# Expert tiles of a macaron block: gated values kept as high, rest, high in three columns of 64

## The chip, the cores and the metric

The kernel runs on one core of a Trainium2 chip. The metric is the device time of one execution in microseconds (us), lower is better; the median of several runs is compared.

## The reference

Six layers in a row work on an input of 16 x 256 tokens with 128 values each. The change touches only the routed part of the mixture of experts, which occurs twice:

```
logits = x @ router_w.T + expert_bias          # 160 experts
probs = sigmoid(logits)
top_w, top_idx = top_k(probs, 8)               # normalised, times 2.5
h1 = silu(einsum('th,eih->eti', x, w_gate))    # 64 values per token and expert
h1w = h1 * combine.T[:, :, None]
routed = einsum('eti,ehi->th', h1w, w_down)    # back to 128
shared = silu(x @ w_gate_shared.T) @ w_down_shared.T
```

## The kernel before

The kernel is written engine by engine. A table of events (`EVENTS`) gives all engines the same order of stages; the engines meet only at semaphores. The stages are: routing of eight blocks of tokens (with the expert weights brought in beside it), the experts of layer 0, an attention with the second routing in between, the experts again, a second attention with two dense layers.

In an expert stage the tokens lie in `xg`, sorted by expert and padded to 416 tiles of 128 tokens, each tile for one expert. They are worked on in 104 groups of `XG` = 4 tiles, `XGROUPS` in the code; with both stages 208 groups. Numbers are kept as two f16 values, a high part and the rest, so that matmuls in f16 come out nearly as exact as in f32. The weights `wd` for the way back hold the high part of an expert's matrix on partitions 0 to 63 and the rest on 64 to 127.

A group i goes through these steps, each on one engine, each written for a later group than the step after it, so that several groups are under way:

- SyncE brings the tokens, turned, into one of six buffers `xeT` (L449, a DMA that transposes); it issues the one for group i + 6 when the gate matmuls of group i have ended. It also stores finished groups (L453).
- TensorE, `gate(i)`: eight matmuls (L627, L629) into a bank of `e_g`.
- VectorE, `add_low_weights(i)` (L1332): adds the two halves of the result, `hs`. ScalarE, `tanh(i)` (L1003). VectorE, `gated(i)` (L1342): the product `hu` = (tanh + 1) x hs, f32, 4 x 64 columns.
- ScalarE, `high(i)` (L1010): `hu` as f16, written twice side by side, `hh`, 4 x 128 columns. VectorE, `low(i)` (L1350): `hu` minus `hh`, the rest, also written twice side by side, `hl`.
- TensorE, `turn_h(i)` (L641): four transposes of `hh` into a bank of `e_hh`, then four of `hl` into a bank of `e_hl`.
- ScalarE, `copy_high(i)` (L1018), and VectorE, `copy_low(i)` (L1359): both turned parts into `hT`.
- TensorE, `down(i)` (L654): for each tile a matmul with the turned high part and one with the turned rest, added up in a bank of `e_y`. ScalarE, `copy_y(i)` (L1025): the result to `ye`.

TensorE's queue runs, for every i, this:

```python
for i in range(XGROUPS + 5):
    if i < XGROUPS:
        gate(i, to_gate)
    if i >= 5:
        to_down = experts_of(i - 5)
    if 0 <= i - 3 < XGROUPS:
        turn_h(i - 3)
    if i + 1 < XGROUPS:
        to_gate = experts_of(i + 1)
    if i >= 5:
        down(i - 5, to_down)
```

`experts_of` (L613) reads the numbers of four experts from the table `etab` into registers of TensorE's queue; they are the addresses of the weights that the matmuls read. Such a read is a step of the queue itself, as is a step that only waits for semaphores (EVENT_SEMAPHORE in the trace). VectorE's order in round i is L1332 for group i, L1359 for i - 4, L1342 for i - 1, L1350 for i - 2; ScalarE's is L1010 for i - 2, L1018 for i - 4, L1025 for i - 6, L1003 for i.

Of the kernel before, what the change touches and what calls it, by code (L numbers as in the profile page):

```python
# [7 lines left out]
F16 = mybir.dt.float16  # L8
# [6 lines left out]
P = 128  # L15
# [8 lines left out]
EXPERTS, INTER, TOPK = 160, 64, 8  # L24
# [10 lines left out]
XG = 4  # L35
# [193 lines left out]
def build(nc, x, params, params0, params1, consts, consts16, constsb, wgate, wdown, out):  # L229
# [8 lines left out]
    with ExitStack() as ctx:  # L238
# [6 lines left out]
        def carve(area, at, cols, dt=F32):  # L245
            size = 4 if dt in (F32, I32) else 2
            part = area[:, at // 4:at // 4 + cols * size // 4]
            return part if dt == F32 else part.bitcast(dt)
# [25 lines left out]
        arena = sb("arena", [P, 10240])  # L274
# [19 lines left out]
        hs = carve(arena, 36864, 2 * XG * INTER).rearrange("p (i t n) -> p i t n", i=2, t=XG)  # L294
        th = carve(arena, 12288, 2 * XG * INTER).rearrange("p (i t n) -> p i t n", i=2, t=XG)
        hu = carve(arena, 14336, 2 * XG * INTER).rearrange("p (i t n) -> p i t n", i=2, t=XG)
        hh = carve(arena, 16384, 2 * XG * P, F16).rearrange("p (i t c n) -> p i t c n", i=2, t=XG, c=2)
        hl = carve(arena, 18432, 2 * XG * P, F16).rearrange("p (i t c n) -> p i t c n", i=2, t=XG, c=2)
        hT = carve(arena, 20480, 2 * 2 * XG * P, F16).rearrange("p (i h n) -> p i h n", i=2, h=2)
        ye = carve(arena, 24576, YST * XG * D).rearrange("p (i n) -> p i n", i=YST)  # L300

# [29 lines left out]
        e_hh, e_g, e_hl, e_y = bank[0:2], bank[2:4], bank[4:6], bank[6:8]  # L331
# [12 lines left out]
        def c16(name, rows=slice(0, P)):  # L344
            a, w = CONSTS16[name]
            return con16[rows, a:a + w]
# [5 lines left out]
        ident = cc("ident")  # L352
# [180 lines left out]
        def _(pe):  # L533
# [69 lines left out]
            def experts(l):  # L603
                yield 0
                for k in range(2):
                    past = EVENTS.index((("experts", l), 0))
                    done = {stage for stage, _ in EVENTS[:past]}
                    pe.wait_ge(fill_read[k], sum(1 for key, (j, _) in USE.items() if j == k and key[:-1] in done))
                pe.wait_ge(w_done, W_CHUNKS)

                def experts_of(i):
                    tile = i * XG
                    _, values = nc.values_load_multi_w_load_instructions(  # L613
                        etab[tile // P:tile // P + 1, tile % P:tile % P + XG], engines=(mybir.EngineType.PE,),
                        min_val=0, max_val=(EXPERTS - 1) * P,
                        skip_runtime_bounds_check_because="the tile table holds expert numbers only")
                    return values

                def gate(i, experts_in):
                    g = l * XGROUPS + i  # L620
                    pe.wait_ge(xe_in[g % XLD], 16 * (g // XLD + 1))
                    if g >= 2:
                        pe.wait_ge(hs_ready, g - 1)
                    w = wg[:, :, :, :].rearrange("p e h n -> p (e h n)")
                    for t, e in enumerate(experts_in):
                        xh, xl = [xeT[:, g % XLD, h, t * P:(t + 1) * P] for h in range(2)]
                        nc.tensor.matmul(e_g[g % 2][:, t * P:(t + 1) * P], xh, w[:, bass.ds(e, P)], start=(t == 0), stop=False,  # L627
                                         skip_group_check=True)
                        mm = nc.tensor.matmul(e_g[g % 2][:, t * P:t * P + INTER], xl, w[:, bass.ds(e, INTER)], start=False,  # L629
                                              stop=True, skip_group_check=True)  # L630
                    mm.then_inc(hid_full, 1)

                def turn_h(i):
                    g = l * XGROUPS + i
                    for dst, src, made, copied, done in ((e_hh, hh, hh_ready, hTh_ready, hh_turned),
                                                         (e_hl, hl, hl_ready, hTl_ready, hl_turned)):
                        pe.wait_ge(made, g + 1)
                        if g >= 2:
                            pe.wait_ge(copied, g - 1)
                        for t in range(XG):  # L640
                            mm = nc.tensor.transpose(dst[g % 2][:, :].bitcast(F16)[:, t * P:(t + 1) * P],  # L641
                                                     src[:, g % 2, t, :, :].rearrange("p c n -> p (c n)"), c16("ident"))
                        mm.then_inc(done, 1)

                def down(i, experts_in):
                    g = l * XGROUPS + i
                    pe.wait_ge(hTh_ready, g + 1)
                    pe.wait_ge(hTl_ready, g + 1)
                    if g >= 2:
                        pe.wait_ge(ye_ready, g - 1)  # L650
                    w = wd[:, :, :].rearrange("p e n -> p (e n)")
                    for t, e in enumerate(experts_in):
                        for h in range(2):
                            mm = nc.tensor.matmul(e_y[g % 2][:, t * D:(t + 1) * D], hT[:, g % 2, h, t * P:(t + 1) * P],  # L654
                                                  w[:, bass.ds(e, P)], start=(t == 0 and h == 0), stop=(h == 1),
                                                  skip_group_check=True)
                    mm.then_inc(y_full, 1)

                to_gate = experts_of(0)
# [11 lines that stand above are left out]
                pe.wait_ge(ye_ready, (l + 1) * XGROUPS)  # L671
# [267 lines left out]
        def _(act):  # L939
# [55 lines left out]
            def experts(l):  # L995
                yield 0

                def tanh(i):
                    g = l * XGROUPS + i
                    act.wait_ge(hs_ready, g + 1)  # L1000
                    if g >= 2:
                        act.wait_ge(hu_ready, g - 1)
                    nc.scalar.activation(th[:, g % 2, :, :], hs[:, g % 2, :, :], ACT.Tanh, scale=0.5).then_inc(th_ready, 1)  # L1003

                def high(i):
                    g = l * XGROUPS + i
                    act.wait_ge(hu_ready, g + 1)
                    if g >= 2:
                        act.wait_ge(hh_turned, g - 1)
                    nc.scalar.copy(hh[:, g % 2, :, :, :], hu[:, g % 2, :, :].unsqueeze(2)  # L1010
                                   .broadcast_to([P, XG, 2, INTER])).then_inc(hh_ready, 1)

                def copy_high(i):
                    g = l * XGROUPS + i
                    act.wait_ge(hh_turned, g + 1)
                    if g >= 2:
                        act.wait_ge(y_full, g - 1)
                    nc.scalar.copy(hT[:, g % 2, 0, :], e_hh[g % 2][:, :].bitcast(F16)[:, 0:XG * P]).then_inc(hTh_ready, 1)  # L1018

                def copy_y(i):  # L1020
                    g = l * XGROUPS + i
                    act.wait_ge(y_full, g + 1)
                    if g >= YST:
                        act.wait_ge(y_stored[g % YST], 16 * (g // YST))
                    nc.scalar.copy(ye[:, g % YST, :], e_y[g % 2][:, :]).then_inc(ye_ready, 1)  # L1025

                for i in range(XGROUPS + 6):
                    if 0 <= i - 2 < XGROUPS:
                        high(i - 2)
                    if 0 <= i - 4 < XGROUPS:  # L1030
                        copy_high(i - 4)
                    if 0 <= i - 6 < XGROUPS:
                        copy_y(i - 6)
                    if i < XGROUPS:
                        tanh(i)
# [98 lines left out]
        def _(dve):  # L1134
# [187 lines left out]
            def experts(l):  # L1322
# [22 lines left out]
                def low(i):  # L1345
                    g = l * XGROUPS + i
                    dve.wait_ge(hh_ready, g + 1)
                    if g >= 2:
                        dve.wait_ge(hl_turned, g - 1)
                    nc.vector.tensor_tensor(hl[:, g % 2, :, :, :], hu[:, g % 2, :, :].unsqueeze(2)  # L1350
                                            .broadcast_to([P, XG, 2, INTER]), hh[:, g % 2, :, :, :],
                                            ALU.subtract).then_inc(hl_ready, 1)

                def copy_low(i):
# [283 lines left out]
```

## Time and profile before

| | |
|---|---|
| median of 3 runs | 2608.77 us (2602.56 to 2613.29) |
| profiled execution, its time | 2606.46 us |
| its span, first to last instruction | 2604.7 us |
| busy: TensorE, its weight loads | 1677.3 us (64%), 1065.8 us (41%) |
| busy: VectorE, ScalarE, GpSimd | 1634.8 us (63%), 1231.3 us (47%), 1036.1 us (40%) |
| mean granted TensorE clock | 0.813 of full speed |
| expert stages, first gate matmul to last L1025 | 407.5 to 661.2 us, 1527.4 to 1785.9 us |

In the rows below PE is TensorE, PEld its weight loads, PEldq a step of its queue, DVE VectorE, ACT ScalarE, SPq SyncE's queue; L641 is a line of the code. Busy counts the engine's instructions, not the steps of its queue. In a row of the timeline stand start and length in us, engine, line, operation, what is written <- read, shape, how many, and in brackets the idle time ahead of it with the event that the trace takes for its end. All the tiles of the expert stages lie in one memory area, so they all are called `arena` there.

### The profile page before, as it was taken

The numbers are of one execution on the slowest core, as the hardware profiler recorded it, in microseconds if no ns is written. First come the engines' busy times: TensorE is split into PE (matmuls) and PEld (weight loads), VectorE is DVE, ScalarE is ACT, GpSimd is POOL, SyncE is SP. The second block draws the span as 40 slices with busy tenths as digits, with TensorE's granted clock in tenths as the row PEclk, the third lists the DMA queues.
The fourth block names the chain that finished last, engine by engine and source line by source line (L and its number), as shares of the span: only waits on it lengthen the run. The fifth ranks groups of instructions, "written<-read, shape, count | busy, mean of one in ns | idle before, by whom it ended". The sixth has DMA issues, their size and how long they took to land.

```text
span 2604.7 us, 48336 instructions
## 1 busy us (share of the span) xinstructions
PE 1677.3 (64%) x16306; PEld 1065.8 (41%) x16306; DVE 1634.8 (63%) x5099; ACT 1231.3 (47%) x2217; POOL 1036.1 (40%) x1041
## 2 busy tenths in 40 slices
PE   1212115777189887887998237773448888888886
PEld 1111114555134444444554135552225555555554
DVE  5787856878345768668666748773445556555443
ACT  1211115888135544544554048883215556565554
POOL 4777771000666566666134620004664324420000
PEclk9655558999569888888998579997558889898898
DMA  9533219999211111111000169994111101100000
GB/s 376 218 114 127 87 48 175 222 210 216 73 43 45 36 42 44 47 46 45 15 27 33 45 136 218 216 213 125 43 47 31 26 24 33 33 19 6 6 6 9
DMA packets 381003, 229.46 MB, mean 88 GB/s; under 512 B 240736, under 2 KB 355552, under 8 KB 379104
## 3 DMA queue, kind: packets, MB, share of 16 engines
q1 hardware_dynamic: 348000, 159.19, 25.8%
q0 software_dynamic: 32768, 67.17, 8.8%
q8 instruction: 142, 2.33, 0.4%
q14 instruction: 93, 0.76, 0.1%
HBM read 54.29 MB, written 117.44 MB: 66 GB/s over the span
## 4 chain that ended last, share of the span: by engine, by line
PE 38%; DVE 24%; issue 16%; POOL 13%; ACT 7%; DMA 1%; DVEq 0%; SPq 0%; ACTq 0%; POOLq 0%
POOL xg L504 12%; PE bank L654 4%; PE bank L685 3%; DVE nmax L1426 3%; PE two_k L775 3%; PE bank L814 3%; DVE rarea L1284 3%; PE two_q L743 3%; PE two_k L627 2%; PE bank L892 2%; PE bank L904 2%; DVE arena L1359 2%; PE two_q L751 2%; PE two_k L787 2%; POOL yk L521 2%
## 5 line engine op out<-in xcount | busy, mean ns | idle before, releaser
L521 POOL DMA_INDIRECT yk<-yg,idx_all x512 | 491.9, 961 | 696.0 <-DVE xs_all L1392 282.6
L504 POOL DMA_INDIRECT xg<-rarea,idx_all x512 | 527.9, 1031 | 328.0 <-DVE idx_all L1277 174.6
L1426 DVE TENSOR_REDUCE nmax<-two_q 128x4 f32<-128x1024 f32 (+1 forms) x256 | 261.6, 1022 | 261.1 <-PE two_q L751 258.5
L1088 ACT ACTIVATE arena<-two_k 128x1024 f32<-128x1024 f32 (+1 forms) x256 | 220.9, 863 | 259.9 <-PE two_k L793 258.5
L1332 DVE TENSOR_REDUCE arena<-two_k 128x256 f32<-128x512 f32 x208 | 143.7, 691 | 166.8 <-PE two_k L629 166.5
L545 PE MATMUL bank<-con,xn 128*128 128x128 f32 x128 | 28.7, 365 | 314.5 <-ACT xn L964 258.5
L964 ACT ACTIVATE xn<-xs_all,ln 128x128 f32<-128x128 f32 x128 | 52.6, 482 | 282.7 <-DVE ln L1195 282.7
L627 PE MATMUL two_k<-wg,arena 128*128 x832 | 124.7, 231 | 76.7 <-DMA arena<-xg 75.1
L1284 DVE SCALAR_TENSOR_TENSOR rarea<-rarea,s 128x160 bf16<-128x160 f32 x512 | 166.5, 381 | 3.8
L654 PE MATMUL bank<-wd,arena 128*128 x1664 | 135.4, 222 | 49.7 <-DVE arena L1359 33.9
L775 PE MATMUL two_k<-con,alphaI 128*128 128x256 f16 x1024 | 155.4, 302 | 4.5 <-ACT arena L1088 4.5
L685 PE MATMUL bank<-xT,parx 128*128 128x512 f32 x224 | 147.1, 744 | 7.3 <-DVE rarea L1492 4.6
L1010 ACT CAST arena<-arena 128x512 f16<-128x512 f32 x208 | 128.6, 618 | 48.2 <-DVE arena L1342 48.0
L545 PEld LDWEIGHTS bank<-con,xn 128*128 128x128 f32 x128 | 19.1, 183 | 319.9 <-ACT xn L964 235.4
L1003 ACT ACTIVATE arena<-arena 128x256 f32<-128x256 f32 x208 | 86.7, 417 | 129.6 <-DVE arena L1332 121.0
L1080 ACT ACTIVATE arena<-bank,con 128x128 f16<-128x128 f32 x256 | 79.9, 364 | 142.6 <-PE bank L762 141.8
L1350 DVE TENSOR_TENSOR arena<-arena 128x512 f16<-128x512 f32 x208 | 142.0, 683 | 0.0
L654 PEld LDWEIGHTS bank<-wd,arena 128*128 128x128 f16 x1664 | 95.4, 97 | 88.4 <-issue 84.4
L775 PEld LDWEIGHTS two_k<-con,alphaI 128*128 128x128 f16 x1024 | 109.0, 109 | 55.0 <-issue 34.5
L787 PE MATMUL two_k<-arena,con 32*128 32x256 f16 (+2 forms) x1280 | 131.2, 249 | 0.0
L743 PE MATMUL two_q<-con,alphaI 128*128 128x256 f16 x512 | 86.8, 298 | 64.4 <-DVE nmax L1426 64.4
L641 PE MATMUL two_q<-con,arena 128*128 128x128 f16 x832 | 81.1, 220 | 72.1 <-ACT arena L1018 61.3
(171 smaller groups left out, 4029.3 us busy)
## 6 DMA issues: line engine op xcount, KB each, us to landing
yg<-arena SPq DMA_DIRECT2D x208, 256.0 KB, 3.1
xg<-yk SPq DMA_DIRECT2D x52, 512.0 KB, 11.6
arena<-wdown SPq DMA_DIRECT2D x8, 1280.0 KB, 7.2
xg<-rarea,idx_all POOLq DMA_INDIRECT x512
yk<-yg,idx_all POOLq DMA_INDIRECT x512
arena<-wgate SPq DMA_DIRECT2D x4, 1280.0 KB, 15.0
arena<-xg SPq DMA_TRANSPOSE x208, 3.7
xs_all<-x SPq DMA_DIRECT2D x8, 256.0 KB, 8.6
```

Source lines behind the costliest of these rows:

```text
L504: nc.gpsimd.indirect_dma_start(xg, bass.IndirectOffsetOnAxis(idx_all[:, b, c:c + 1], 0), xrow[:, b % 2, t, :], None).then_inc(scattered[b ...
L521: nc.gpsimd.indirect_dma_start(yk[:, n % YBUF, k, :], None, yg, bass.IndirectOffsetOnAxis(idx_all[:, s, c:c + 1], 0)).then_inc(gathered[n ...
L627: nc.tensor.matmul(e_g[g % 2][:, t * P:(t + 1) * P], xh, w[:, bass.ds(e, P)], start=(t == 0), stop=False, skip_group_check=True)
L654: mm = nc.tensor.matmul(e_y[g % 2][:, t * D:(t + 1) * D], hT[:, g % 2, h, t * P:(t + 1) * P], w[:, bass.ds(e, P)], start=(t == 0 and h == ...
L685: nc.tensor.matmul(b_f[k][:, :], wq[:, n * P:(n + 1) * P], mid, start=True, stop=False, skip_group_check=True).then_inc(fill_full[k], 1)
L743: nc.tensor.matmul(b_q[j][:, qt * 256:qt * 256 + keys], lhs, rhs, start=(qt == 0), stop=False, skip_group_check=True)
L775: nc.tensor.matmul(b_k[j][:, kt * SEQ:(kt + 1) * SEQ], alphaI[:, half, h, :], c16("nd")[:, (1 - kt) * P:(3 - kt) * P], start=(kt == 0 and ...
L787: nc.tensor.matmul(b_k[j][:, c:c + nq], c16("ones", rows), nmaxT2[rows, K % 2, q0:q0 + nq], start=False, stop=False, skip_group_check=True)
L1088: nc.scalar.activation(pbuf[:, i:i + 2, 0:COLS[a]], two_k[:, :, 0:COLS[a]], ACT.Exp).then_inc(exp_done, 1)
L1284: ins = nc.vector.scalar_tensor_tensor(out=dump[:, k, :], in0=slot_[:, t, :], scalar=s8[:, t, k:k + 1], in1=probs[:, t, :], op0=ALU.is_equ ...
L1332: nc.vector.tensor_reduce(hs[:, g % 2, :, :], halves.rearrange("p t h n -> p t n h"), AX.X, ALU.add).then_inc(hs_ready, 1)
L1426: nc.vector.tensor_reduce(nmax[:, k % 2, c:c + 64].rearrange("p (j c) -> p j c", j=2)[:, :, 0:QT], two_q[:, :, :].rearrange("p j (t k) -> ...
```

## The change

The gated values of a tile are kept in one place `hhl` as three blocks of 64 columns: high, rest, high. ScalarE writes the blocks 0 and 2 in one operation, VectorE subtracts once and writes block 1. TensorE turns blocks 0 and 1 (high, rest) into `e_hh` and blocks 1 and 2 (rest, high) into `e_hl`. The matmuls of `down` stay as they are: high x high weights + rest x rest weights from the first, rest x high weights + high x rest weights from the second, the same four products as before. Since both turns now read both parts, the waits for `hh_ready` and `hl_ready` stand ahead of the first transposes, and ScalarE waits until both turns have read the buffer.

```diff
-        hh = carve(arena, 16384, 2 * XG * P, F16).rearrange("p (i t c n) -> p i t c n", i=2, t=XG, c=2)
-        hl = carve(arena, 18432, 2 * XG * P, F16).rearrange("p (i t c n) -> p i t c n", i=2, t=XG, c=2)
+        hhl = carve(arena, 16384, 2 * XG * 3 * INTER, F16).rearrange("p (i t c n) -> p i t c n", i=2, t=XG, c=3)
...
                 def turn_h(i):
                     g = l * XGROUPS + i
-                    for dst, src, made, copied, done in ((e_hh, hh, hh_ready, hTh_ready, hh_turned),
-                                                         (e_hl, hl, hl_ready, hTl_ready, hl_turned)):
-                        pe.wait_ge(made, g + 1)
+                    pe.wait_ge(hh_ready, g + 1)
+                    pe.wait_ge(hl_ready, g + 1)
+                    for dst, c, copied, done in ((e_hh, 0, hTh_ready, hh_turned), (e_hl, 1, hTl_ready, hl_turned)):
                         if g >= 2:
                             pe.wait_ge(copied, g - 1)
                         for t in range(XG):
                             mm = nc.tensor.transpose(dst[g % 2][:, :].bitcast(F16)[:, t * P:(t + 1) * P],
-                                                     src[:, g % 2, t, :, :].rearrange("p c n -> p (c n)"), c16("ident"))
+                                                     hhl[:, g % 2, t, c:c + 2, :].rearrange("p c n -> p (c n)"), c16("ident"))
                         mm.then_inc(done, 1)
...
                     act.wait_ge(hu_ready, g + 1)
                     if g >= 2:
-                        act.wait_ge(hh_turned, g - 1)
-                    nc.scalar.copy(hh[:, g % 2, :, :, :], hu[:, g % 2, :, :].unsqueeze(2)
+                        act.wait_ge(hl_turned, g - 1)
+                    nc.scalar.copy(hhl[:, g % 2, :, 0:3:2, :], hu[:, g % 2, :, :].unsqueeze(2)
                                    .broadcast_to([P, XG, 2, INTER])).then_inc(hh_ready, 1)
...
                     dve.wait_ge(hh_ready, g + 1)
                     if g >= 2:
                         dve.wait_ge(hl_turned, g - 1)
-                    nc.vector.tensor_tensor(hl[:, g % 2, :, :, :], hu[:, g % 2, :, :].unsqueeze(2)
-                                            .broadcast_to([P, XG, 2, INTER]), hh[:, g % 2, :, :, :],
+                    nc.vector.tensor_tensor(hhl[:, g % 2, :, 1, :], hu[:, g % 2, :, :], hhl[:, g % 2, :, 0, :],
                                             ALU.subtract).then_inc(hl_ready, 1)
```

The order of the instructions stays; what moves is the waits. On TensorE's queue, in the middle of an expert stage, before the change (two_q is the bank of `e_hh`, the bank of the next row that of `e_hl`; the names in brackets are semaphores, hTh_ready and hTl_ready those of the copies L1018 and L1359 that free a bank):

```order
L613 TENSOR_LOAD etab
L641 MATMUL two_q<-con,arena 128x128 [waits hTh_ready,hh_ready]
L641 MATMUL two_q<-con,arena 128x128 x3
L641 MATMUL bank<-con,arena 128x128 [waits hTl_ready,hl_ready]
L641 MATMUL bank<-con,arena 128x128 x3
L613 TENSOR_LOAD etab
L654 ISA [waits ye_ready,hTl_ready,hTh_ready]
```

and with the change:

```order
L613 TENSOR_LOAD etab
L641 MATMUL two_q<-con,arena 128x128 [waits hTh_ready,hl_ready,hh_ready]
L641 MATMUL two_q<-con,arena 128x128 x3
L641 MATMUL bank<-con,arena 128x128 [waits hTl_ready]
L641 MATMUL bank<-con,arena 128x128 x3
L613 TENSOR_LOAD etab
L654 ISA [waits ye_ready,hTl_ready,hTh_ready]
```

The wait for hl_ready has moved from the fifth transpose to the first; the fifth has one wait left.

On ScalarE at the start of an expert stage, the copy `high`, as a difference:

```order
-L1010 CAST arena<-arena 128x512 [waits hh_turned,hu_ready]
+L1010 CAST arena<-arena 128x4x2x64 [waits hl_turned,hu_ready]
 L1018 COPY arena<-two_q 128x512 [waits hh_turned]
 L1003 ACTIVATE arena<-arena 128x256 [waits hu_ready,hs_ready]
-L1010 CAST arena<-arena 128x512 [waits hh_turned,hu_ready]
+L1010 CAST arena<-arena 128x4x2x64 [waits hl_turned,hu_ready]
```

The copy stands where it stood and writes as many columns; it waits for the second turn of two groups before in place of the first.

## Rows read from the trace of the kernel before

**Rows 1.** Busy us of PE, PEld, DVE, ACT, POOL in one stretch; clock; DMA

```profile
422.00:642.00 220.00, 166.43 (x2184) 125.91 (x2182) 177.73 (x365) 185.56 (x364) 0.00 (x0) 0.99 1.11 220
```

**Rows 2.** Waits in 422 to 642 us: in total, times, longest

```profile
DVE arena L1332 <- PE two_k L629: 42.1, 89, 1.1
...
PE bank L654 <- DVE arena L1359: 15.7, 41, 0.6
```

**Rows 3.** Timeline, TensorE, two groups: start, length, then instruction [idle before <-releaser]

```profile
634.97 0.23 PE L627 MATMUL two_k<-wg,arena 128*128 x1
...
635.84 0.38 PE L641 MATMUL two_q<-con,arena 128*128 128x128 f16 x4 [0.26 <-ACT arena L1018]
...
636.05 0.39 PE L641 MATMUL bank<-con,arena 128*128 128x128 f16 x4
...
637.00 0.70 PE L654 MATMUL bank<-wd,arena 128*128 x8 [0.56 <-DVE arena L1359]
...
637.64 0.23 PE L627 MATMUL two_k<-wg,arena 128*128 x1
...
638.86 0.38 PE L641 MATMUL two_q<-con,arena 128*128 128x128 f16 x4 [0.62 <-ACT arena L1018]
...
640.16 0.23 PE L627 MATMUL two_k<-wg,arena 128*128 x1
```

**Rows 4.** Line L613 in those groups: ns min/median/max, first and last start

```profile
L613 PEldq TENSOR_LOAD <-etab x1: 329/329/329, 635.3 to 635.3; - x1
L613 PEldq TENSOR_LOAD <-etab x1: 763/763/763, 636.0 to 636.0; - x1
L613 PEldq TENSOR_LOAD <-etab x1: 655/655/655, 638.0 to 638.0; - x1
L613 PEldq TENSOR_LOAD <-etab x1: 329/329/329, 639.0 to 639.0; - x1
```

**Rows 5.** Line L613 in a third group

```profile
L613 PEldq TENSOR_LOAD <-etab x2: 332/334/335, 459.2 to 459.9; - x2
```

**Rows 6.** Timeline, TensorE, that group's gate and the next

```profile
458.86 0.23 PE L627 MATMUL two_k<-wg,arena 128*128 x1
...
461.04 0.23 PE L627 MATMUL two_k<-wg,arena 128*128 x1
```

**Rows 7.** Timeline, the other engines beside rows 3

```profile
635.61 1.28 SPq L449 DMA_TRANSPOSE arena<-xg  x1
...
636.88 0.68 DVE L1350 TENSOR_TENSOR arena<-arena 128x512 f16<-128x512 f32 x1
...
637.00 0.62 ACT L1010 CAST arena<-arena 128x512 f16<-128x512 f32 x1 [0.25 <-DVE arena L1342]
...
638.27 1.23 SPq L449 DMA_TRANSPOSE arena<-xg  x1
...
638.27 0.69 DVE L1332 TENSOR_REDUCE arena<-two_k 128x256 f32<-128x512 f32 x1 [0.71 <-PE two_k L629]
```

**Rows 8.** Groups by line, VectorE: count, busy us, mean ns, idle before

```profile
L1350 DVE TENSOR_TENSOR arena<-arena 128x512 f16<-128x512 f32 x208 | 142.0, 683 | 0.0
...
L1342 DVE SCALAR_TENSOR_TENSOR arena<-arena 128x256 f32<-128x256 f32 x208 | 86.2, 414 | 0.0
```

**Rows 9.** Groups by line, ScalarE

```profile
L957 ACT CAST arena<-arena 128x2560 f16<-128x2560 f32 x8 | 18.5, 2317 | 80.6 <-DVE wd L1170 80.6
...
L952 ACT CAST wg<-arena 128x2560 f16<-128x2560 f32 x4 | 9.2, 2318 | 21.5 <-DMA arena<-wgate 21.5
```

**Rows 10.** Steps of TensorE's queue: whole span, then one turn near 1533 us

```profile
L639 PEldq EVENT_SEMAPHORE  x412: 51/51/51, 416.1 to 1781.9; - x138
L650 PEldq EVENT_SEMAPHORE  x206: 51/51/51, 421.6 to 1784.3; - x103
L639 PEldq EVENT_SEMAPHORE  x2: 51/51/51, 1533.1 to 1533.2; - x2
L613 PEldq TENSOR_LOAD <-etab x1: 333/333/333, 1533.4 to 1533.4; - x1
```

## The prediction

> **What bounds the kernel now.** The change touches only the two stretches in which the expert tiles are computed, so I read those. First the busy time of the engines in the first of them, from 422 to 642 us [rows 1]: a group of four tiles has 24 matmuls, so 2184 of them are 91 groups in 220 us, 2.42 us a group. No engine is full: ScalarE 185.56 us (0.84), VectorE 177.73 (0.81), TensorE 166.43 (0.76), at a granted clock of 0.99 of 2.4 GHz. So something that is not counted as busy sets the pace. Next the waits [rows 2]: VectorE stands still 89 times, once a group and 42.1 us in all, until the gate matmuls (L629) have ended. VectorE waits for TensorE, hardly the other way round.
>
> What TensorE waits for is seen in its own order of work [rows 3]. From 634.97 to 637.64 and to 640.16 it does two groups: gate matmuls (first L627 row), transposes (L641), down matmuls (L654), next gate. Before the transposes and before the down matmuls its queue reads four expert numbers into registers (L613, a sequencer step that counts as idle) [rows 4]. The read at 635.3 takes 0.329 us and the transposes follow at 635.84; the one at 638.0 takes 0.655 and they follow at 638.86, 0.2 us after its end. The second read at 636.0 takes 0.763, ends at 636.76, and the down matmuls come at 637.00; the one at 639.0 takes 0.329. Each time the work restarts about 0.2 us behind the end of a read. The trace writes these pauses down to ACT L1018 or DVE L1359, the last semaphore event that it saw; but down(i-5) needs the copy that VectorE made one round earlier, so it is not that copy that ends the wait. A group in which both reads are short [rows 5] takes 461.04 - 458.86 = 2.18 us [rows 6]; the two above, with one long read each, take 2.67 and 2.52. The mean of 2.42 lies between them. **TensorE's instruction queue sets the pace**, and reads that are stretched from 0.33 to 0.65 or 0.76 us set its scatter. The long second read lies beside a transposing DMA that SyncE issues at 635.61 [rows 7]; that this stretches it is my reading.
>
> **The change, part by part.**
> *VectorE's subtraction* (L1350) writes 256 columns instead of 512. It takes 683 ns now [rows 8]; the nearest row is the 128x256 operation of L1342 with 414 ns, so 0.27 us less, 208 times: 56 us of VectorE's busy time. On the path: nothing. It ends at 637.56, and VectorE then stands idle for 0.71 us until the gate at 638.27 [rows 7]; a longer idle time is all that comes of it. Were that cover gone, VectorE's own 177.73/91 = 1.95 us a group would be the pace, under every group measured.
>
> *ScalarE's high copy* (L1010) still writes 512 columns, now in runs of 64 with a gap of 64 between two. L952 writes 64-column runs with such gaps and takes 2318 ns, L957 writes the same 2560 columns without gaps in 2317 [rows 9]: 0.
>
> *The moved waits.* The first four transposes now wait for the subtraction too. That ended at 637.56, and its group is turned at 638.86 [rows 3, 7]: 1.3 us to spare, 0.27 more after the change. Behind them in the queue stand the second read and the down matmuls, and nothing of it is late. The high copy waits for all eight transposes of two groups before, not four: they ended at 636.05 + 0.39 = 636.44, and the copy at 637.00 waits for the gated product (L1342) anyway [rows 7]: 0.5 us to spare. Only the first groups of a stretch, where the pipeline fills, wait for the subtraction itself; they gain or lose some tenths of a us. SyncE's and GpSimd's queues keep every DMA.
>
> *The removed queue step.* A matmul carries one wait; the others stand ahead of it in a step of their own on TensorE's queue. There are 412 at L639 now, two in each turn but the first two [rows 10]. L650, which has three waits in all, has one step per group, so a step takes two waits: the first transposes with their three waits need one step, the fifth with its one wait needs none. That leaves 208 of the 412 (the first two turns, which have none, get one each), 204 fewer. That step stands ahead of the second read, in the queue that sets the pace, so the read begins earlier by its price. Below, the price is its recorded 51 ns. Above: two such steps and the read after them begin at 1533.1, 1533.2 and 1533.4, 0.15 us a step, but that spacing also holds the queueing of four transposes, which stays [rows 10]. I take **0.10 us**, between the two; 204 x 0.10 = 20.4 us if each read ends earlier by as much as it begins.
>
> Not each will. A second read that is held up by something outside ends when that lets go, and then beginning earlier wins nothing. TensorE's idle time ahead of the down matmuls is 15.7 us [rows 2]; a fully stretched read leaves 0.56 [rows 3], so that is 28 of 89 groups, a third. I take the gain in the other two thirds: 204 x 2/3 x 0.10 = **14 us**. With 51 ns it is 7, with 0.15 us in all groups 31.
>
> The sum against the profiled execution: 2606.46 - 14 = 2592.5 (its span is 2604.7, and 1.8 lie around it). The median of the runs, 2608.77, is 2.3 above it, so the forecast is **2595 us**.
>
> **A rule against this.** ScalarE is the fullest engine of the stretch, 0.84, and its work stays as it is [rows 1]; were it the one that binds, at 185.56/91 = 2.04 us a group, the change would give nothing: 2608.8. The Trainium skill (Perfetto Trace Analysis, Identifying the Most-Contended Engine) says so: find the bottleneck by occupancy and improve that engine first. The trace does not bear it out: 2.04 is under the 2.18 of the fastest group shown, and TensorE restarts behind its reads [rows 3, 4, 6].
>
> **The rivals.**
> *Nothing comes of it* (2608.8): the step was hidden, or what goes is given back in longer reads, or ScalarE binds (0.02 of the chance). For it: stretched reads make up the mean's 2.42 - 2.18 = 0.24 us a group [rows 1, 6], more than the change wins. Against it: the restart 0.2 us behind a read, whether that was long or short. Chance 0.10.
>
> *VectorE is on the path after all.* The shorter subtraction would then give its whole 0.27 us: 208 x 0.269 = 56, so 2553. For it: the waits name DVE L1359 ahead of the down matmuls. Against it: VectorE's 89 waits for the gate [rows 2]. Chance 0.05.
>
> *Slower: reads that now run into the DMA.* The second read that began at 639.0, 0.7 us behind SyncE's issue at 638.27, stayed short; the one at 636.0, 0.4 behind the issue at 635.61, did not [rows 4, 7]. The change moves the former to 0.6 behind. If stretching reaches that far, the groups with a long first read, which I put at a third (68), get a second long one: 68 x (0.76 - 0.33) = 29 us, less the 14 won: 15 slower, 2624. It decides from the point where half of these groups are hit; below it the 14 us win. Chance 0.07.
>
> **How the numbers follow.** The forecast's own case, a gain between 7 and 31 us, has 0.78. 0.5% of this kernel, about what a measurement can tell from no change, is 13 us, and the 14 lie on that line: 0.43 of it I count as faster, 0.35 as the same. With the VectorE rival, faster is 0.48; with the case of nothing, the same is 0.45; slower 0.07. The range runs from 2608.8 - 31 = 2578 to no gain, plus 2 us of the runs' scatter, 2611; outside lie the VectorE rival, the slower one and some scatter, under 0.2.
>
> **What would show it.** In the changed kernel's profile: L1350 at about 415 ns with VectorE's idle time ahead of L1332 longer by the difference; L1010 still near 618; half of the steps at L639; a group with two short reads 2.08 instead of 2.18 us from gate to gate, the shortening between the transposes and the down matmuls. The forecast is wrong if such a group still takes 2.18 (the step was hidden), if L1332 begins later than the gate's end (VectorE binds), if the transposes wait for L1350, or if more than half of the reads are long.

## The result, and the profile after

The changed kernel takes **2565.24 us** (median of 4 runs, 2559.72 to 2567.54) against 2609.11 us of the kernel before, measured beside it: ratio 0.9831, 95% interval 0.9805 to 0.9857, 44 us faster. The forecast was 2595 us, the range 2578 to 2611: the direction is right, the gain is three times the forecast and outside the range.

The span of the profiled execution fell from 2604.7 to 2563.3 us. The expert stages again, with the columns of [rows 1]; 2352 matmuls are 98 groups in 220 us, 2.24 us a group instead of 2.42:

```profile
422.00:642.00 220.00, 179.76 (x2352) 135.41 (x2350) 166.77 (x391) 186.08 (x394) 0.00 (x0) 0.99 1.18 232
```

In the order of [rows 1]: TensorE 179.76 us, more by the groups it does more; VectorE 166.77 (177.73 before), less by the shorter subtraction; ScalarE 186.08 (185.56 before). The clock is the same 0.99. The waits of the same stretch, as [rows 2]:

```profile
DVE arena L1332 <- PE two_k L629: 46.5, 93, 1.7
...
ACT arena L1025 <- DMA yg<-arena: 23.6, 28, 1.5
...
PE bank L654 <- DVE arena L1358: 3.1, 9, 0.6
...
PE two_q L641 <- DVE arena L1350: 0.3, 1, 0.3
```

VectorE still waits for the gate in nearly every group. TensorE's idle time ahead of the down matmuls, by the row that names VectorE's copy, fell from 15.7 to 3.1 us (41 times to 9); the transposes wait for the moved subtraction once, 0.3 us. New is ScalarE's wait for finished stores (L1025), 23.6 us. The groups by line answer to [rows 8, 9]:

```profile
L1350 DVE TENSOR_TENSOR arena<-arena 128x256 f16<-128x256 f32 x208 | 87.2, 419 | 1.2 <-PE bank L641 0.2
...
L1010 ACT CAST arena<-arena 128x512 f16<-128x512 f32 x208 | 128.6, 618 | 27.9 <-DVE arena L1342 26.5
```

The subtraction takes 419 ns (683 before), ScalarE's copy with gaps 618. And the steps of TensorE's queue, as [rows 10]:

```profile
L639 PEldq EVENT_SEMAPHORE  x206: 51/51/641, 414.8 to 1737.0; - x103
...
L613 PEldq TENSOR_LOAD <-etab x416: 325/331/892, 370.9 to 1739.1; - x139
```

206 steps at L639 instead of 412 (the two at the first turns stand at L636). A group with two short reads, as [rows 5, 6], from TensorE's timeline:

```profile
555.34 0.23 PE L627 MATMUL two_k<-wg,arena 128*128 x1
...
557.44 0.23 PE L627 MATMUL two_k<-wg,arena 128*128 x1
```

and its reads:

```profile
L613 PEldq TENSOR_LOAD <-etab x2: 329/330/332, 555.7 to 556.3; - x2
```

From gate to gate 2.10 us; the prediction had 2.08 in place of 2.18.

To see where the time went I took groups 8 to 98 of both stages apart in every kernel's trace: the time from a group's first gate matmul to the next group's, the sum of the two register reads (L613) that begin in it, and the rest, which is the difference. "Long" counts reads over 0.36 us among the 360 reads of these groups.

| kernel | median us | us a group | reads | rest | long |
|---|---|---|---|---|---|
| before | 2609.11 | 2.444 | 0.851 | 1.593 | 134 |
| after | 2565.24 | 2.224 | 0.751 | 1.473 | 73 |
| e1 waits only | 2567.01 | 2.218 | 0.728 | 1.490 | 59 |
| e2 step back | 2604.96 | 2.463 | 0.869 | 1.594 | 144 |
| e6 before, DMA later | 2589.50 | 2.348 | 0.754 | 1.593 | 66 |
| e5 after, DMA later | 2566.24 | 2.248 | 0.770 | 1.479 | 84 |
| e8 stores by GpSimd | 2586.01 | 2.389 | 0.923 | 1.467 | 192 |
| e9 e8, DMA later | 2612.23 | 2.521 | 1.054 | 1.466 | 178 |
| e10 e8, store at gate's start | 2576.51 | 2.284 | 0.815 | 1.469 | 129 |
| e12 before, store first | 2576.77 | 2.293 | 0.698 | 1.595 | 31 |
| e13 after, store first | 2562.30 | 2.209 | 0.732 | 1.476 | 60 |
| e3 after, two waits less | 2558.66 | 2.188 | 0.766 | 1.422 | 92 |
| e4 after, three waits less | 2543.45 | 2.184 | 0.809 | 1.376 | 126 |
| e11 e10 and e4 | 2555.02 | 2.199 | 0.932 | 1.266 | 158 |

The gain is two terms of about the same size: the rest fell by 0.120 us a group (208 x 0.120 = 25 us) and the reads by 0.100 us (21 us), together 46, against 44 us between the medians and 41 between the two profiled executions. The parts are those of the profiled execution, which can lie some us off the median of its kernel (e8's 10 us and e6's 9 above it, e12's 7 below).

The two reads of a group did not change alike. Of the 180 second reads, those ahead of the down matmuls, 70 were long before and 16 are now; of the 180 first ones, 64 and 57. In the mean a second read fell from 0.431 to 0.356 us, a first one from 0.420 to 0.395: three quarters of the term of the reads are the second ones.

The medians of the experiments stand against the kernel before of their own session, 2603 to 2607 us.

### The profile page after: what moved, and what is told of

Its sections match the earlier page's. It is cut to its first block, busy times and chain, and to the rows that moved or that the text cites. A ratio compares the mean times of both kernels' runs of the same rounds, so it can differ in the third digit from the quotient of the medians.

```text
span 2563.3 us, 48132 instructions
## 1 busy us (share of the span) xinstructions
PE 1672.1 (65%) x16306; PEld 1065.5 (42%) x16306; DVE 1583.9 (62%) x5099; ACT 1207.9 (47%) x2217; POOL 1039.5 (41%) x1041
## 4 chain that ended last, share of the span: by engine, by line
PE 38%; DVE 23%; issue 15%; POOL 14%; ACT 7%; DMA 2%; SPq 1%; DVEq 0%; ACTq 0%; POOLq 0%
POOL xg L504 12%; PE bank L654 3%; PE bank L685 3%; DVE nmax L1425 3%; PE bank L814 3%; PE two_k L775 3%; DVE rarea L1284 3%; PE two_q L743 3%; PE bank L892 2%; PE two_k L627 2%; PE bank L904 2%; PE two_q L751 2%; PE two_k L787 2%; POOL yk L521 2%; PE two_q L641 2%
## 5 line engine op out<-in xcount | busy, mean ns | idle before, releaser
L1332 DVE TENSOR_REDUCE arena<-two_k 128x256 f32<-128x512 f32 x208 | 143.9, 692 | 173.4 <-PE two_k L629 172.1
L1025 ACT COPY arena<-bank 128x512 f32<-128x512 f32 x208 | 123.0, 592 | 29.7 <-DMA yg<-arena 27.2
L627 PEld LDWEIGHTS two_k<-wg,arena 128*128 128x128 f16 x832 | 81.8, 98 | 104.3 <-issue 82.5
```

The costliest lines, as they stand in the source:

```text
L1332: nc.vector.tensor_reduce(hs[:, g % 2, :, :], halves.rearrange("p t h n -> p t n h"), AX.X, ALU.add).then_inc(hs_ready, 1)
```

## The experiments

### Which part of the change won the time

**e1** is the kernel before with TensorE's waits as in the changed one; the two buffers and the subtraction of 512 columns stay.

```diff
                 def turn_h(i):
+                    pe.wait_ge(hh_ready, g + 1)
+                    pe.wait_ge(hl_ready, g + 1)
                     for dst, src, made, copied, done in ((e_hh, hh, hh_ready, hTh_ready, hh_turned),
                                                          (e_hl, hl, hl_ready, hTl_ready, hl_turned)):
-                        pe.wait_ge(made, g + 1)
```

> The kernel before with one edit: the waits for hh_ready and hl_ready both stand ahead of the first transposes; the copies stay doubled, the subtraction stays 512 columns wide. Theory (the removed queue step): the whole gain is here, a ratio near 0.983 (about 2565 us), the part of a group that is not register reads 1.47 us in place of 1.59, 208 steps at L639. Rival (VectorE's shorter subtraction was on the path): no change, 2609 us. A split between the two would show as a ratio between 0.985 and 0.998.

Measured: 2567.01 us, ratio 0.9841 (0.9793 to 0.9889). That is the changed kernel's ratio within the interval, with half of the steps of TensorE's queue and VectorE's subtraction as long as before:

```profile
L640 PEldq EVENT_SEMAPHORE  x206: 51/51/779, 415.3 to 1740.5; - x103
...
L1351 DVE TENSOR_TENSOR arena<-arena 128x512 f16<-128x512 f32 x208 | 142.7, 686 | 0.8
```

So the 51 us that VectorE's busy time lost (1634.8 to 1583.9 over the span) bought nothing that can be measured (the interval reaches 12 us to either side; the groups take 2.218 and 2.224 us); the moved waits alone make the gain.

**e2** is the changed kernel with the step put back:

```diff
                     for dst, c, copied, done in ((e_hh, 0, hTh_ready, hh_turned), (e_hl, 1, hTl_ready, hl_turned)):
+                        if c == 1:
+                            pe.wait_ge(hl_ready, g + 1)
```

> The changed kernel with one edit: the fifth transpose waits for hl_ready once more, which is already fulfilled, so that the queue step ahead of it is there again; the subtraction stays 256 columns wide (about 419 ns). Theory: the gain is gone, a ratio near 1.00 (about 2609 us), 1.59 us a group outside the reads, over 400 steps at L639. Rival (the subtraction): still about 2565 us.

Measured: 2604.96 us, ratio 0.9996 (0.9975 to 1.0018). The steps are back:

```profile
L641 PEldq EVENT_SEMAPHORE  x412: 51/51/529, 415.2 to 1784.6; - x138
```

The whole gain is gone, and the reads are long again too (144 of 360). The one buffer `hhl`, the short subtraction and the place of the first waits are all still there: one wait instruction a group decides some 40 us. Both terms hang on it.

### The term of the reads

The step comes out in the rest. Why do the reads get shorter? In the kernel before, SyncE waits for the gate in most groups: in [rows 7] its DMA at 638.27 begins with VectorE's L1332, at the gate's end, and in groups 8 to 98 so do 128 of its 181 transposing DMAs, within 0.1 us. In the changed kernel 3 of 181 do. SyncE's timeline there:

```profile
563.01 1.46 SPq L449 DMA_TRANSPOSE arena<-xg  x1
564.51 1.26 SPq L453 DMA_DIRECT2D yg<-arena  x1
565.82 1.40 SPq L449 DMA_TRANSPOSE arena<-xg  x1
567.27 0.57 SPq L453 DMA_DIRECT2D yg<-arena  x1
567.89 1.67 SPq L449 DMA_TRANSPOSE arena<-xg  x1
569.61 0.57 SPq L453 DMA_DIRECT2D yg<-arena  x1
```

and the gate's ends beside it, by VectorE's L1332:

```profile
564.74 0.69 DVE L1332 TENSOR_REDUCE arena<-two_k 128x256 f32<-128x512 f32 x1 [0.54 <-PE two_k L629]
...
566.83 0.69 DVE L1332 TENSOR_REDUCE arena<-two_k 128x256 f32<-128x512 f32 x1 [0.41 <-PE two_k L629]
...
569.18 0.69 DVE L1332 TENSOR_REDUCE arena<-two_k 128x256 f32<-128x512 f32 x1 [0.30 <-PE two_k L629]
```

SyncE issues one DMA behind the other with 0.04 or 0.05 us between them and no tie to the gate: a load and a store together cost it some 2.0 us (1.30 + 0.57 and the gaps), more where an issue is held up, 2.13 in the mean, and the group now takes 2.22. So it runs behind, and its issues no longer stand where they stood. For the stores: before, 149 of 179 ended their issue between some 0.2 us ahead of a gate's start and 0.9 us behind it; now 36 of 177 do, and 141 end later, up to 2.2 us behind. e6 tests the place of SyncE's issues without touching the step.

**e6** is the kernel before, with the issue of the transposing DMA moved to the end of the transposes (some 1.1 us later by the trace, in the median of groups 8 to 98):

```diff
                         if g >= XLD:
                             sp.wait_ge(hid_full, g - XLD + 1)
+                        if i >= XLD + 3:
+                            sp.wait_ge(hl_turned, g - XLD - 3 + 1)
                         sp.dma_start_transpose(xeT[:, g % XLD, :, :], xg_load[i]).then_inc(xe_in[g % XLD], 16)
```

> The kernel before with one edit on SyncE: the transposing DMA that was issued at the end of a group's gate matmuls also waits for the end of the transposes of that round, about 0.9 us later. Theory (register reads are stretched where they lie beside the issue of that DMA, so their share falls when it is issued at another time): reads 0.68 us a group in place of 0.85, 1.59 outside them, 208 x 0.17 = 35 us, about 2573 us. Rival (the reads are stretched by something else, or by the DMA's traffic at any time): reads stay near 0.85 us a group, 2609 us.

Measured: 2589.50 us, ratio 0.9925 (0.9902 to 0.9947), between the two. The table explains it: the reads fall from 0.851 to 0.754 us, as in the changed kernel, and the rest stays at 1.593. That is the second term alone, 18 us. **e5**, the same wait in the changed kernel:

> The changed kernel, but SyncE's transposing DMA of a group also waits for the end of the transposes that follow the gate it waits for (as in e6). In the changed kernel SyncE's queue already runs behind: none of its transposing DMAs begins at the end of a gate. Theory (the gain is a shorter queue step in every group, some 24 us, plus some 20 us of shorter register reads because the DMA's issue is no longer tied to the gate's end): the wait changes nothing that matters, 2565 us within 6, reads at L613 as short as in the changed kernel. Rival (the removed step lets the reads lie better against the DMA, so that its place decides): 2580 or more, or under 2550.

Measured: 2566.24 us, ratio 0.9839 (0.9823 to 0.9856), as the theory had it.

### What stretches a read: not the transposing DMA

**e8** takes the stores from SyncE, which then has room and waits for the gate again:

```diff
 # SyncE
-                    if i >= XAHEAD:
-                        g = l * XGROUPS + i - XAHEAD
-                        sp.wait_ge(ye_ready, g + 1)
-                        sp.dma_start(yg_store[i - XAHEAD], ye[:, g % YST, :].rearrange("p (t d) -> p t d", t=XG)
-                                     ).then_inc(y_stored[g % YST], 16)
...
 # GpSimd
+            def experts(l):
+                yield 0
+                for i in range(XGROUPS):
+                    g = l * XGROUPS + i
+                    pool.wait_ge(ye_ready, g + 1)
+                    nc.gpsimd.dma_start(yg_store[i], ye[:, g % YST, :].rearrange("p (t d) -> p t d", t=XG)
+                                        ).then_inc(y_stored[g % YST], 16)
```

> The changed kernel with the expert stages' stores issued by GpSimd's queue, which is idle there, instead of SyncE's. SyncE is left with one transposing DMA a group, some 1.3 us, and so waits for the gate again: its issue comes at once behind the end of each gate. Theory (the issue at the end of the gate stretches the register reads): more than a third of the reads at L613 are long again, 0.1 us a group comes back, 208 groups: 2585 us. Rival 1 (the reads are shorter in the changed kernel for another reason): 2565 us with reads as there. Rival 2 (SyncE's full queue is what sets the pace of the changed kernel): under 2550 us.

Measured: 2586.01 us, ratio 0.9917 (0.9901 to 0.9934), to the microsecond what the theory said, with 192 long reads. **e9** adds the later issue of e6 to it:

> As e8 (stores by GpSimd), and SyncE's transposing DMA also waits for the end of the transposes. Only the place of the DMA's issue differs from e8. Theory: the reads are short again and the kernel is faster than e8 by some 20 us, at 2565 us or a little under, since SyncE's queue has room. Rival (the place of the issue doesn't matter): the same time as e8 within 5 us.

Measured: 2612.23 us, ratio 1.0029 (1.0015 to 1.0044). The theory wanted 20 us less than e8 and got 26 more; the reads grew to 1.054 us. So e8's hit had the wrong reason behind it: a later issue of the transposing DMA doesn't make the reads short. It has a say all the same, since nothing else differs from e8: there are fewer long reads, 178, but they take 0.73 us in the mean instead of 0.57. What makes a read long shows when the reads are set against the stores. In the kernel before, SyncE's timeline around [rows 3, 4, 7]:

```profile
634.36 1.18 SPq L453 DMA_DIRECT2D yg<-arena  x1
635.61 1.28 SPq L449 DMA_TRANSPOSE arena<-xg  x1
636.93 0.57 SPq L453 DMA_DIRECT2D yg<-arena  x1
```

The store's issue ends at 634.36 + 1.18 = 635.54 and the next one's at 637.50. Of the four reads in [rows 4], the one at 636.0, 0.46 us behind the first, takes 763 ns and the one at 638.0, 0.5 us behind the second, 655; those at 635.3 and 639.0 (1.5 us behind) take 329. Over the 356 reads of both stages that I set against the stores: of 146 that begin 0.3 to 1.1 us behind the end of a store's issue 123 are long, of the other 210 only 13. In the changed kernel only 75 reads begin there (67 long; 8 of the other 281 are). In e8 221 do (178 long), in e9 174 (165 long). It is the stores that moved out of the reads' way, not the reads alone: of the 180 second reads before 71 begin in that stretch, and if each began 0.14 us earlier, as in the changed kernel, with the stores where they were, it would be 69; in the changed kernel it is 17.

The kernel before also holds the experiment in which one of the two is missing: at the start of a stage SyncE only loads, at its end it only stores. The reads (L613) and SyncE's two DMAs in the second stage:

```profile
L613 PEldq TENSOR_LOAD <-etab x11: 325/332/342, 1530.1 to 1543.8; - x11
...
L449 SPq DMA_TRANSPOSE arena<-xg x11: 1224/1302/1898, 1528.7 to 1543.4; - x11
...
L613 PEldq TENSOR_LOAD <-etab x17: 328/333/615, 1763.3 to 1783.8; - x17
...
L453 SPq DMA_DIRECT2D yg<-arena x16: 359/360/628, 1761.6 to 1786.0; - x16
```

From 1530.1 to 1543.8 there are transposing DMAs and no store, and no read is over 342 ns. The last transposing DMA of the stage is issued from 1762.9 to 1764.1 and lands some 3.3 us after it began; of the 12 reads that begin 6 us behind its start and later, with stores alone, four are long, up to 579 ns. It is so in both stages of all 14 traces: with loads alone not one long read, with stores alone 118 of 310.

**e12** makes it a test: the kernel before, with only SyncE's order in a round changed.

```diff
                 for i in range(XGROUPS + XAHEAD):
-                    if i < XGROUPS:
-                        g = l * XGROUPS + i
-                        if g >= XLD:
-                            sp.wait_ge(hid_full, g - XLD + 1)
-                        sp.dma_start_transpose(xeT[:, g % XLD, :, :], xg_load[i]).then_inc(xe_in[g % XLD], 16)
+                    if i < XGROUPS and l * XGROUPS + i >= XLD:
+                        sp.wait_ge(hid_full, l * XGROUPS + i - XLD + 1)
                     if i >= XAHEAD:
...
+                    if i < XGROUPS:
+                        g = l * XGROUPS + i
+                        sp.dma_start_transpose(xeT[:, g % XLD, :, :], xg_load[i]).then_inc(xe_in[g % XLD], 16)
```

> The kernel before with one change: in each round SyncE issues the store ahead of the transposing DMA, both behind the wait for the gate. Nothing goes from TensorE's queue. Theory (the store's place decides): the store's issue ends some 0.6 us behind the gate's end instead of 1.9, reads behind it are few, 0.68 us a group instead of 0.85: 2607 less 208 x 0.17 = 2571 us. Rival (the transposing DMA's place decides; it begins 0.6 us later only): between 2590 and 2607 us.

Measured: 2576.77 us, ratio 0.9896 (0.9873 to 0.9919), 27 us faster than the kernel before where the theory had 36 and the rival at most 17. SyncE's timeline, in which the store now comes at the gate's end:

```profile
541.69 0.36 SPq L450 DMA_DIRECT2D yg<-arena  x1
542.10 1.33 SPq L454 DMA_TRANSPOSE arena<-xg  x1
543.89 0.36 SPq L450 DMA_DIRECT2D yg<-arena  x1
```

and the reads beside it:

```profile
L613 PEldq TENSOR_LOAD <-etab x2: 334/334/335, 541.4 to 542.1; - x2
L613 PEldq TENSOR_LOAD <-etab x3: 328/333/337, 543.6 to 546.0; - x3
```

The store's issue ends at 542.05; 0.3 to 1.1 us behind it lie 542.35 to 543.15, and TensorE's reads at 541.4, 542.1 and 543.6 miss that. 31 of 360 reads are long instead of 134, and the rest is the same 1.595 us. The swap also moves the load, by 0.5 us; that the store's place makes the second term is shown by this run together with the stretches with one of the two alone, and with e10, in which only the store moves.

**e10** leaves SyncE's DMA at the gate's end, as in e8, and moves GpSimd's stores to the start of a gate (`pool.wait_ge(y_full, g + 2)` for all but the last group):

> As e8 (stores by GpSimd's queue, SyncE's transposing DMA at the end of the gate), but a group's store also waits for the down matmuls of the next group, so that its issue begins at about the start of a gate instead of after ScalarE's copy. New theory, from the reads of all runs so far: what stretches a register read is the store (L453 or GpSimd's), not the transposing DMA; a read that begins 0.3 to 1.0 us behind the end of a store's issue is long, in e8 as in the kernel before. Here that stretch of time lies where TensorE reads nothing: nearly all reads short, 0.68 us a group instead of 0.92, e8's 2586 less 208 x 0.24: 2536 us. Rival (the transposing DMA at the gate's end stretches them): as e8, 2586 us.

Measured: 2576.51 us, ratio 0.9881 (0.9850 to 0.9911). With the transposing DMA where it was in e8, the store's move takes 0.108 us of reads from a group and 10 us from the median; the other 40 us expected don't come. 129 reads are long, only 11 of them among the 12 that begin 0.3 to 1.1 us behind the store's issue. Here GpSimd issues the store while SyncE issues a load:

```profile
559.77 0.75 POOL L530 DMA_DIRECT2D yg<-arena  x1 [1.51 <-PE bank L659]
```

and SyncE's begins at 559.85 and takes 1.38 us. It ends 0.71 us behind the end of the store's issue (561.23 and 560.52). Most long reads begin 1.1 to 1.4 us behind the end of the store's issue (92 of 129), so the stretch comes later by about what the other issue lasts longer. That the store then waits for the load's issue is a guess; no run tried it.

**e13** is the changed kernel with e12's order:

> The changed kernel with the same swap: store ahead of the transposing DMA in each round. Theory: reads 0.68 us instead of 0.75, 2565 less 208 x 0.07 = 2550 us. Rival (SyncE's queue is already full there, so its order changes nothing): 2565 us.

Measured: 2562.30 us, ratio 0.9837 (0.9814 to 0.9860), no difference from the changed kernel: the rival is right. SyncE's queue is nearly full there, 92% of the time it issues; its stores come late in the group whatever their order, and there is little left to win (60 long reads instead of 73).

### What binds next

**e3** is the changed kernel without two waits of the down matmuls that the transposes just ahead of them in the queue have already waited for; this takes a step from L650:

```diff
                 def down(i, experts_in):
-                    pe.wait_ge(hTh_ready, g + 1)
-                    pe.wait_ge(hTl_ready, g + 1)
+                    if i + 2 >= XGROUPS:
+                        pe.wait_ge(hTh_ready, g + 1)
+                        pe.wait_ge(hTl_ready, g + 1)
```

> The changed kernel without the waits of the down matmuls for hTh_ready and hTl_ready, which the transposes just ahead of them already waited for (kept for the last two groups); with one wait left the queue step at L650 goes too. Theory (any step of TensorE's queue costs its price): another 0.11 us a group, 1.36 outside the reads, 208 x 0.11 = 23 us, so about 2542 us. Rival (with the pace at 2.22 us SyncE's issues and the DMA queue are the next limit): the time stays near 2565 us, while TensorE waits for tokens or ScalarE for stores.

Measured: 2558.66 us, ratio 0.9821 (0.9773 to 0.9869); the interval doesn't part it from the changed kernel. **e4** also drops the gate's wait for VectorE's addition from group 4 on, which a wait ahead of it in the queue implies (the one for `hl_ready` of the group four before, which VectorE makes after that addition):

```diff
                 def gate(i, experts_in):
-                    if g >= 2:
+                    if g >= 2 and i < 4:
                         pe.wait_ge(hs_ready, g - 1)
```

> The changed kernel without the down matmuls' repeated waits (e3) and without the gate's wait for VectorE's addition of two groups before (later waits imply it), so that two more steps of TensorE's queue go in each group. Theory (a step is worth 0.12 us a group wherever it stands, and nothing else is full): 2565 - 2 x 25 = 2515 us. Rival (the DMA queue and SyncE's queue, which already ran behind in e3, set the pace from here): 2555 us, no more than 5 us from e3's 2558.66.

Measured: 2543.45 us, ratio 0.9764 (0.9747 to 0.9780): the fastest of all, 22 us under the changed kernel by the medians and 17 by the ratios, less than half of what 0.12 us a step would give and more than the rival allowed. The rest falls by 0.051 and 0.046 us, but the reads rise, 126 are long, and ScalarE's waits for stores grow. Waits of e4 from 422 to 620 us:

```profile
ACT arena L1026 <- DMA yg<-arena: 32.5, 28, 2.7
...
PE bank L655 <- ACT arena L1026: 12.0, 17, 1.9
```

TensorE now waits for ScalarE's copy of the result, which waits for a store to land. **e11** puts e4's edits on e10, with SyncE's queue free:

> e10 and e4 together: stores by GpSimd at the start of a gate, and the two further steps of TensorE's queue gone. Theory (pace is what TensorE's queue does besides its reads, 1.37 us in e4, plus reads of 0.68): 2.05 us a group, 2515 us. Rival (the DMA engines, at 245 GB/s in e4, can move no more): as e4, 2540 us.

Measured: 2555.02 us, ratio 0.9801 (0.9774 to 0.9828). The theory's 2515 is missed, since the reads are 0.932 us a group there, 158 of them long; why they are long there stays open. The rest is the lowest of all: against e10, from which e11 differs by e4's edits alone, it fell from 1.469 to 1.266 us, 0.10 for each of the two steps. With SyncE's queue full (96% of groups 8 to 98 are issues in the changed kernel, e3 and e4) the same two steps brought 0.051 and 0.046. The full queue doesn't set the changed kernel's own pace, though: with room in it, in e8, e9 and e10, the rest is 1.466 to 1.469 us, against 1.473.

## Why the prediction was right and wrong

- **The bound**: right for the kernel before. TensorE's queue set the pace: e1 leaves every engine's work as it was and wins all of the gain, e2 takes it away with one wait a group.
- **The subtraction**: right in both numbers, 419 ns and nothing on the path (e1). VectorE's idle time ahead of L1332 did not grow by the difference, 0.27 us, but from 0.47 to 0.50 us a wait, since the group itself became 0.2 us shorter. ScalarE's copy and the moved waits cost nothing, as said: one wait for L1350, 0.3 us.
- **The rule weighed against it**: by occupancy ScalarE was the engine to improve, at 0.84; the time fell by 1.7% with ScalarE's work unchanged. The rule doesn't hold here: a queue's own steps count as no engine's busy time.
- **The price of the step**: 0.10 us was near. In groups with two short reads the median time from gate to gate fell from 2.249 us (50 groups) to 2.121 (110 groups), 0.128, and the rest by 0.120 in the mean. The recorded 51 ns is less than half of it. The Trainium skill (Perfetto Trace Analysis, Sequencer-only Instruction) says that the profile shows such a step's execution alone, without its wait and the semaphore's way; the trace agrees, 51 ns in the row and 0.12 us off the group.
- **First step that failed**: "I take the gain in the other two thirds". The third was read from TensorE's idle time ahead of the down matmuls, by way of reads held up "by something outside" that would end at the same moment all the same. As a count it was near, 70 of 180 second reads were long; that nothing is won there was wrong. Outside the reads such groups fell as much as the others, from 1.599 us (66 groups) to 1.464 (13), and in all groups it is 208 x 0.120 = 25 us instead of 14.
- **Second, and larger in its consequence**: the reads were held constant. Their share, which the prediction itself put at 0.24 us a group above the fastest, fell by 0.10 us, 21 us in all, most of it in the second reads of the third that was written off, because the stores now come later in the group. The prediction wrote that "SyncE's and GpSimd's queues keep every DMA" and asked no more; what had to be asked is whether SyncE, with some 2.0 us of issues a group, would still wait for the gate at a pace of 2.2.
- **"That this stretches it is my reading"** was wrong: the transposing DMA by itself stretches nothing (loads alone: no long read), the store ahead of it does. The rival of reads that run into the DMA rested on that reading, and reads became fewer that are long, not more.
- **VectorE on the path** is excluded by e1, which has a time near the changed kernel's without a shorter subtraction. The rival's 2553 was 12 us from the result, for a wrong reason.

## What to carry to other kernels

Where no engine is full, take a group's time apart into what the queue of the pacing engine does, step by step; a wait too many on that queue, recorded with 0.05 us, cost 0.10 to 0.13 us here, and half as much where another queue was full as well. When a change makes such a loop faster, ask of every other queue whether it still has time to wait for the loop: one that begins to run behind no longer issues its DMAs at the same place of a round, and what those DMAs disturb changes with it. Before blaming a DMA for a disturbance, look for the stretch of the same trace in which it runs alone.

## What the runs showed that I had not expected

- A register read of TensorE's queue takes 0.33 us, but up to 0.8 where it begins 0.3 to 1.1 us behind the end of a store's issue (123 of 146 such reads before); the store's row has ended by then. The Trainium skill (Perfetto Trace Analysis, DMA Instruction — HWDGE (DVE, Sync)) says that a DMA's row doesn't hold the movement of its data; that fits, but which part of the store's work holds the read no run here shows. In the changed kernel nearly all long reads begin somewhere from 0.3 to 1.2 us behind the issue's end, and the middle half of them ends between 1.27 and 1.45 us behind it, so it looks as if a read were held until something is over.
- Swapping two DMA issues of SyncE, with nothing else changed, made the kernel before 27 us faster (e12), 0.6 of what the change itself won.
- The three steps that were taken from TensorE's queue did not bring the same: 0.12 us a group at L639, 0.051 at L650 and 0.046 at L623, the last two while SyncE's queue was full already. With room in that queue the last two brought 0.203 together (e10 to e11), so it was not their place that made them cheap.
- e8 came out to the microsecond as expected by a theory that e9 refuted.
